# A four-layer graph network on one core: the outer message of the first layer mapped before its three components are made

## What was changed

The message tile holds the 64 factors `w2 * ms` instead of their products with the three components of the direction. It is transposed in three parts instead of four: the scalars; the factors with the x component of the 64 other vector entries; and the y and z components of those. Two block-diagonal weights, 128 x 64 each, map the second and third part. ScalarE copies the four results of 32 columns into a new tile `products`. Two new VectorE steps at the end of `leaky` multiply the mapped factors by the unit vector and add the x, y and z results into `gate_v`. The normalized direction goes to a new tile `unit` instead of back into `attr`. The store of the values and that of the tops go one round later, and the direction's load waits for `ln2_step`.

```diff
     "lin_s": (97, 128), "lin_v": (128, 32), -> "lin_s": (97, 128), "lin_vx": (128, 64), "lin_vyz": (128, 64),
...
@@ messages @@
-            outer = chain.did(dve.tensor_tensor(view(0, C0), w[:, :, 64:128], es, ALU.mult).then_inc(chain.sem, 1))
+            factor = view(0, C0) if outer_to is not None else m[:, :, 97:161]
+            outer = chain.did(dve.tensor_tensor(factor, w[:, :, 64:128], es, ALU.mult).then_inc(chain.sem, 1))
...
-            dve.wait_ge(chain.sem, chain.after(outer))
-            chain.did(dve.tensor_tensor(
-                outer_to, spread(view(0, C0), 2, [P, TILES, 3, C0]),
-                spread(e1[:, :, 0:3], 3, [P, TILES, 3, C0]), ALU.mult).then_inc(chain.sem, 1))
+            if outer_to is not None:
+                dve.wait_ge(chain.sem, chain.after(outer))
+                (the same operation)
@@ edge_logits @@
-            steps = 2 + 8 + 4
+            steps, leaky_steps = 2 + 7 + 4, 5
-                mid, mid_t = two("mid", [P, TILES, 97 + 3 * P], own=own), sb("mid_t", [P, 4, CHUNK], own=own)
+                mid, mid_t = two("mid", [P, TILES, 97 + 2 * P], own=own), sb("mid_t", [P, 3, CHUNK], own=own)
+                unit = [sb(f"unit_{k}", [P, TILES, 6], own=own) for k in range(4)]
+                products, outer_v = two("products", [P, TILES, P], own=own), sb("outer_v", [P, TILES, 3, C1], own=own)
... load_vectors
-                        sp.wait_ge(mid_step.sem, mid_step.after((s.g - 3) * steps))
+                        sp.wait_ge(ln2_step.sem, ln2_step.after((s.g - 3) * 2))
... store_values
-                        sp.wait_ge(val_sb.sem, val_sb.after(2 * s.g + 2))
+                        sp.wait_ge(leaky_step.sem, leaky_step.after((s.g + 1) * leaky_steps))
...
-                                          (store_values, 6), (store_tops, 7)])
+                                          (store_values, 7), (store_tops, 8)])
... PE messages_t
-                        for k in range(4):
-                            pe.wait_ge(agg_sb.sem, agg_sb.after(4 * s.g + k - 1))
+                        for k in range(3):
+                            pe.wait_ge(agg_sb.sem, agg_sb.after(3 * s.g + k - 1))
... PE values
-                            cut, to = slice((2 * r + t) * P, (2 * r + t + 1) * P), 224 * t
+                            cut, to = slice((2 * r + t) * P, (2 * r + t + 1) * P), 256 * t
                             pe.matmul(psum[:, 3, to:to + 128], mid_t[0:97, 0, cut], W("lin_s"), start=True, stop=True)
-                            for i in range(3):
-                                last = pe.matmul(psum[:, 3, to + 128 + 32 * i:to + 160 + 32 * i],
-                                                 mid_t[:, 1 + i, cut], W("lin_v"), start=True, stop=True)
+                            pe.matmul(psum[:, 3, to + 128:to + 192], mid_t[:, 1, cut], W("lin_vx"), start=True, stop=True)
+                            last = pe.matmul(psum[:, 3, to + 192:to + 256], mid_t[:, 2, cut], W("lin_vyz"), start=True, stop=True)
... ACT values
-                            act.wait_ge(leaky_step.sem, leaky_step.after((s.g - 1) * 3))
+                            act.wait_ge(leaky_step.sem, leaky_step.after((s.g - 1) * leaky_steps))
...
-                        act.activation(gate_v[s.slot][:, two_, 64:].rearrange("p t (c i) -> p t i c", i=3),
-                                       ps[:, :, 128:].rearrange("p t (i c) -> p t i c", i=3), ACT.Copy) \
-                            .then_inc(val_sb.sem, 1)
+                        act.activation(products[s.slot][:, two_, :], ps[:, :, 128:], ACT.Copy).then_inc(val_sb.sem, 1)
... DVE ln2
-                            attr[s.quad][:, :, 1:6], attr[s.quad][:, :, 1:6],
+                            unit[s.quad][:, :, 1:6], attr[s.quad][:, :, 1:6],
                             spread(stats[s.slot][:, 52:56], 2, [P, TILES, 5]), ALU.mult).then_inc(chain.sem, 1))
... DVE leaky
+                        of, shape = products[s.slot], [P, TILES, 3, C1]
+                        k = chain.did(dve.tensor_tensor(
+                            outer_v[:], spread(of[:, :, 0:C1], 2, shape),
+                            spread(unit[s.quad][:, :, 1:4], 3, shape), ALU.mult).then_inc(chain.sem, 1))
+                        dve.wait_ge(values_out[s.slot].sem, values_out[s.slot].after(s.half))
+                        dve.wait_ge(chain.sem, chain.after(k))
+                        chain.did(dve.tensor_tensor(
+                            gate_v[s.slot][:, :, 64:].rearrange("p t (c i) -> p t i c", i=3), outer_v[:],
+                            of[:, :, C1:].rearrange("p t (i c) -> p t i c", i=3), ALU.add).then_inc(chain.sem, 1))
...
-    "lin_v": L0["lin_wv"]
+    "lin_vx": diagonal(L0["lin_wv"][0:64], L0["lin_wv"][64:128]), "lin_vyz": diagonal(L0["lin_wv"][64:128], L0["lin_wv"][64:128])
```

More of the change, by code:

```diff
@@ L50 @@
     "offsets": (128, 224),
-    "lin_s": (97, 128), "lin_v": (128, 32), "adot": (128, 64),
+    "lin_s": (97, 128), "lin_vx": (128, 64), "lin_vyz": (128, 64), "adot": (128, 64),
     "proj_s": (128, 128), "proj_b": (128, 256), "proj_v": (128, 128),
@@ L75 @@
     ("adot", (0, 128), 0.4), ("mean_cols", (0, 128), 1.0 / 64),
-    ("lin_v", (0, 64), S3), ("lin_v", (96, 128), S3 / float(np.sqrt(2.0))),
+    ("lin_vx", (0, 64), S3), ("lin_vx", (96, 128), S3 / float(np.sqrt(2.0))),
+    ("lin_vyz", (32, 64), S3 / float(np.sqrt(2.0))), ("lin_vyz", (96, 128), S3 / float(np.sqrt(2.0))),
     ("f2_s", (0, 128), 0.5), ("f2_v", (0, 128), 0.5),
@@ L363, in messages @@
             dot = chain.did(dve.tensor_tensor(view3(1)[:, :, 0], view3(1)[:, :, 0], view3(1)[:, :, 2], ALU.add).then_inc(chain.sem, 1))
-            dve.wait_ge(chain.sem, chain.after(outer))
-            chain.did(dve.tensor_tensor(
-                outer_to, spread(view(0, C0), 2, [P, TILES, 3, C0]),
-                spread(e1[:, :, 0:3], 3, [P, TILES, 3, C0]), ALU.mult).then_inc(chain.sem, 1))
+            if outer_to is not None:
+                dve.wait_ge(chain.sem, chain.after(outer))
+                chain.did(dve.tensor_tensor(
+                    outer_to, spread(view(0, C0), 2, [P, TILES, 3, C0]),
+                    spread(e1[:, :, 0:3], 3, [P, TILES, 3, C0]), ALU.mult).then_inc(chain.sem, 1))
             dve.wait_ge(chain.sem, chain.after(dot))
@@ L1128, in load_vectors @@
                     def load_vectors(s):
-                        precompute(sp, mid_step.after((s.g - 3) * steps), var2_step.after((s.g - 1) * 4))
+                        precompute(sp, ln2_step.after((s.g - 3) * 2), var2_step.after((s.g - 1) * 4))
                         sp.wait_ge(ready.sem, 1)
-                        sp.wait_ge(mid_step.sem, mid_step.after((s.g - 3) * steps))
+                        sp.wait_ge(ln2_step.sem, ln2_step.after((s.g - 3) * 2))
                         sp.wait_ge(var2_step.sem, var2_step.after((s.g - 1) * 4))
@@ L1150, in store_values @@
                     def store_values(s):
-                        precompute(sp, val_sb.after(2 * s.g + 2))
+                        precompute(sp, leaky_step.after((s.g + 1) * leaky_steps))
                         sp.wait_ge(ready.sem, 1)
-                        sp.wait_ge(val_sb.sem, val_sb.after(2 * s.g + 2))
+                        sp.wait_ge(leaky_step.sem, leaky_step.after((s.g + 1) * leaky_steps))
                         sp.dma_start(values_dram[bass.ds(s.g * CHUNK, CHUNK), :].rearrange("(t p) c -> p t c", p=P),
@@ L1273, in values @@
                         if r == 0:
-                            pe.wait_ge(agg_sb.sem, agg_sb.after(4 * s.g + 4))
+                            pe.wait_ge(agg_sb.sem, agg_sb.after(3 * s.g + 3))
                         pe.wait_ge(val_sb.sem, val_sb.after(2 * s.g + r))
                         for t in range(2):
-                            cut, to = slice((2 * r + t) * P, (2 * r + t + 1) * P), 224 * t
+                            cut, to = slice((2 * r + t) * P, (2 * r + t + 1) * P), 256 * t
                             pe.matmul(psum[:, 3, to:to + 128], mid_t[0:97, 0, cut], W("lin_s"), start=True, stop=True)
-                            for i in range(3):
-                                last = pe.matmul(psum[:, 3, to + 128 + 32 * i:to + 160 + 32 * i],
-                                                 mid_t[:, 1 + i, cut], W("lin_v"), start=True, stop=True)
+                            pe.matmul(psum[:, 3, to + 128:to + 192], mid_t[:, 1, cut], W("lin_vx"), start=True, stop=True)
+                            last = pe.matmul(psum[:, 3, to + 192:to + 256], mid_t[:, 2, cut], W("lin_vyz"), start=True, stop=True)
                         last.then_inc(val_mm.sem, 1)
                     def logits(s):
-                        precompute(pe, leaky_step.after((s.g + 1) * 3), logit_sb.after(s.g))
+                        precompute(pe, leaky_step.after(s.g * leaky_steps + 3), logit_sb.after(s.g))
                         pe.wait_ge(ready.sem, 1)
-                        pe.wait_ge(leaky_step.sem, leaky_step.after((s.g + 1) * 3))
```

(27 more changed lines are left out.)

## The program it belongs to

```python
ms = src_s[edge_src] + dst_s[edge_dst]                  # 64 scalars
mv = src_v[edge_src] + dst_v[edge_dst]                  # 32 vectors
h = silu(_ln(edge_scalars @ rw1 + rb1, rg1, rbe1))
h = silu(_ln(h @ rw2 + rb2, rg2, rbe2))
w1, w2, w3, w4, w5 = split(h @ rw3 + roff, [64, 128, 160, 192], axis=1)
rhat = edge_vec * rsqrt(sum(square(edge_vec), -1, keepdims=True) + 1e-12)
Y1 = SQ3 * rhat
o0a, o0b = w1 * ms, w4 * (einsum('eud,ed->eu', mv, Y1) / SQ3)
o1a = (w2 * ms)[:, :, None] * Y1[:, None, :]            # outer: 64 x 3
o1b = w3[:, :, None] * mv                               # 32 x 3
o1c = w5[:, :, None] * (cross(mv, Y1[:, None, :]) / SQ2)
ds, dv = concatenate([o0a, o0b], 1), concatenate([o1a, o1b, o1c], 1)
ls, lv = ds @ lin_ws + lin_bs, einsum('nud,uk->nkd', dv, lin_wv)
alpha, vs, vv = ls[:, :64].reshape(e, 8, 8), ls[:, 64:], lv
a = einsum('ehk,hk->eh', _smooth_leaky(alpha), alpha_dot)
# then a softmax of a over the edges of one destination, and sums of vs and vv
```

## Where the time went without the edit

| | |
|---|---|
| time, median of 3 | 9507.53 us (9492.58 to 9517.57) |
| profiled execution | 9513.68 us, span 9511.8 us |
| PE, PEld busy | 6964.3 us (73%), 6127.7 us (64%) |
| DVE, ACT, POOL busy | 6349.0 us (67%), 4182.1 us (44%), 5118.0 us (54%) |
| 1200 to 1600 us (logits stage): PE, DVE, ACT, POOL | 342.85, 285.82, 190.21, 299.39 us |

### Its profile

The page is one execution under the profiler, slowest core; times in us unless marked ns, Lnnn a source line. Parts: engine busy times, 40 slices in busy tenths (PEclk is TensorE's granted clock), DMA queues, the critical chain, the costliest instruction groups (busy, mean ns, idle before and its releaser), DMA issues. The chain is left out here.

```text
span 9511.8 us, 187507 instructions
## 1 busy us (share of the span) xinstructions
PE 6964.3 (73%) x43168; PEld 6127.7 (64%) x43168; DVE 6349.0 (67%) x22528; ACT 4182.1 (44%) x9729; POOL 5118.0 (54%) x4620
## 2 busy tenths in 40 slices
PE   3666888887333578778799966699955558999655
PEld 2444666666333477777688866588854447999554
DVE  4655777766433488888766667666656666777677
ACT  1333444444111244444444467644445554444344
POOL 3555777776232344444355568655545554444677
PEclk8777887878555699999899989899977779999655
DMA  6764232322666432233245456544444443444455
GB/s 116 141 134 91 76 78 74 79 72 70 122 118 121 91 91 91 91 91 91 85 125 127 124 182 213 179 121 126 123 125 140 141 140 112 119 120 119 135 158 156
DMA packets 1020135, 1119.52 MB, mean 118 GB/s; under 512 B 493014, under 2 KB 681270, under 8 KB 1019664
## 3 DMA queue, kind: packets, MB, share of 16 engines
q1 hardware_dynamic: 837664, 812.91, 32.1%
q0 software_dynamic: 182144, 303.59, 13.2%
HBM read 650.50 MB, written 465.65 MB: 117 GB/s over the span
## 5 line engine op out<-in xcount | busy, mean ns | idle before, releaser
L639 POOL DMA_INDIRECT agg<-seg_rows,edge_idx x1568 | 1539.4, 982 | 890.5 <-issue 615.4
L440 POOL DMA_INDIRECT erow<-e_rows,edge_idx x1176 | 1242.9, 1057 | 1232.9 <-issue 1132.7
L688 POOL TENSOR_TENSOR stats<-stats,power 128x8 f32<-128x8 f32 (+1 forms) x588 | 755.9, 1286 | 1120.0 <-DVE stats L1804 344.8
L389 PE MATMUL banks<-w_all,xt 128*128 128x128 f32 (+1 forms) x2352 | 552.5, 372 | 600.8 <-DVE y_more L915 192.1
L475 PEld LDWEIGHTS banks<-seg,mid 128*128 128x128 f32 x7840 | 932.0, 194 | 15.4
L475 PE MATMUL banks<-seg,mid 128*128 128x128 f32 x7840 | 933.2, 277 | 0.0
L389 PEld LDWEIGHTS banks<-w_all,xt 128*128 128x128 f32 x2352 | 432.8, 249 | 690.5 <-issue 674.4
L523 ACT ACTIVATE mid_t<-banks 128x512 f32<-128x512 f32 x980 | 585.2, 597 | 316.0 <-PE banks L475 311.3
L392 PE MATMUL banks<-w_all,xt 128*128 128x128 f32 x3528 | 652.2, 337 | 0.0
L392 PEld LDWEIGHTS banks<-w_all,xt 128*128 128x128 f32 x3528 | 614.5, 253 | 0.0
L487 PE MATMUL banks<-w_all,mid_t 128*128 128x161 f32 (+1 forms) x2352 | 584.3, 330 | 2.8 <-ACT res L528 2.8
(11 more groups left out here) (261 smaller groups left out, 19525.5 us busy)
## 6 DMA issues: line engine op xcount, KB each, us to landing
dst_row<-in_dst_flat SPq DMA_DIRECT2D x392, 256.0 KB
x_rows<-xo SPq DMA_DIRECT2D x294, 324.0 KB
xin<-x_rows SPq DMA_DIRECT2D x294, 324.0 KB
e_rows<-ets SPq DMA_DIRECT2D x294, 322.0 KB
xin<-in_x SPq DMA_DIRECT2D x196, 324.0 KB
seg_rows<-res SPq DMA_DIRECT2D x196, 322.0 KB
seg_rows<-res SPq DMA_DIRECT2D x98, 384.0 KB
seg_rows<-res SPq DMA_DIRECT2D x98, 338.0 KB
```

What stands on the lines that cost most here:

```text
L389: pe.matmul(flat[:, to + k * cols:to + (k + 1) * cols], of[:, k * P:(k + 1) * P], W(w_s), start=True, stop=True)
L440: pool.indirect_dma_start(erow[s.quad][:, t, 0:EROW], None, table, bass.IndirectOffsetOnAxis(idx[s.slot][:, t:t + 1], 0),).then_inc(rows_i ...
L639: pool.indirect_dma_start(agg[s.quad][:, t, 0:SUM_COLS[layer]], None, seg_rows[layer], bass.IndirectOffsetOnAxis(idx[s.slot][:, t:t + 1], ...
L688: pool.tensor_tensor(st[:, at + n:at + 2 * n], st[:, at:at + n], power[:, 0:n], ALU.pow) \
```

## Timing with the edit

Slower: a run takes 9.5% more time than it did.

The changed kernel took 10407.29 us (median of 8, 10382.43 to 10419.3), the kernel before 9503.45 us beside it; the ratio is 1.0946 with a 95% interval of 1.093 to 1.0962. The forecast was 9435 us.

What follows compares the result with a forecast made beforehand. In the logits stage GpSimd (14.0 us a chunk, full clock) and TensorE (19.6 us, half clock) were taken to alternate as limits; 0.9 us less a chunk, 88 us in 98 chunks, minus some 15 us, gave 9435 us, range 9370 to 9505.

Steps and rivals of the forecast that it cites:

- The last VectorE step now waits for the store of the values: Logits stage: this wait for the store two chunks back, with an earlier clock fall, takes some 15 us off the gain.
- GpSimd sets the pace at full clock, 14.0 us: Logits stage at full clock: eight gathers with gaps, 11.7 us, plus roots, 2.3 us, bound a chunk; the change leaves them.
- VectorE gets two steps of 0.56 us for one of 0.95 us, so the message chain hardly moves: Logits stage, VectorE: the message loses a 0.95 us operation, two of about 0.56 us come behind the logits; little net effect.
- With the clock's share unchanged: Logits stage: with 44% of time still at half clock, a chunk takes 15.1 us, 0.9 us less.
- a half-clock chunk fall by 2.9 us, from 19.6 to 16.7 us: Logits stage, TensorE never idle: fewer loads and matmuls save 1.9 us, four fewer transposes 1.2 us; wider outputs return a little.
- The worry that the clock would fall sooner: Logits stage: less TensorE work inside GpSimd's 14.0 us may lower the clock sooner; shares the 15 us allowance.
- a gain of 73 us: Whole kernel: 88 us saved in 98 logits-stage chunks, less some 15 us, leaving about 9435 us.

## Looking back

### Why the prediction was wrong

**The main cause of the loss, which the forecast didn't weigh, is the round of the stores.** The change moved two stores, of the running maximum with its logits and of the values, one round later. Each tile has two buffers, so the next writer, ScalarE, needs the store of two chunks back, and that store now comes in the writer's own round, in SyncE's queue behind an index load that waits for VectorE's message. Message, store, eviction, linear map, leaky part and next message then run one after another: 25.9 us a chunk in place of 15.3. With both stores put back and all the new arithmetic kept, the kernel took 9445.22 us, 962 us less than the changed kernel's 10407.29 us. The kernel before with the store of the tops a round later, and nothing else, took 10730.8 us (one run) against 9483.22 us. That the wait comes from the place behind the index load is read from the timeline, where the queue goes on 0.2 us after the message; no run moved the store ahead of that load within its round.

**The two loops hide each other.** The store of the tops put back alone left 9763.29 us, with ScalarE waiting 6.9 us a chunk for the store of the values. The store of the values put back alone gave 10386.45 us, no clear difference to 10407.29 us with neither back. The first loop hid the second; counted after it, the second is worth 9763 - 9445 = 318 us.

**"The last VectorE step now waits for the store of the values": the right store, the wrong waiter and size.** The forecast gave up 15 us for this and the clock together and put the move of the other store, that of the tops, at nothing. The two moves cost 962 us: this term is the step of the forecast that failed. The waiter is ScalarE's first copy of the results, which kept its wait for the store and comes before the VectorE step.

The Trainium skill, page "DMA: Bandwidth & Descriptors", section "Anatomy of one DMA — SWDGE (gpsimd) path", states for a DMA on GpSimd's path a fixed cost of about 2 us, most of it the confirmation that the last byte has been written. This store was issued by SyncE, another path, and took as long: issued at 2006.44 us, it released ScalarE's copy at 2008.41 us, 1.97 us later, for 16 KB. That is the smaller part of the 9.6 us that ScalarE waits; 5.1 us of them pass before VectorE's message ends, and 2.6 us go to the issues ahead of the store.

**"GpSimd sets the pace at full clock, 14.0 us": borne out.** The sum was the mean durations of eight gathers with their gaps, 11.7 us, and of the roots, 2.3 us. In 46 of 92 rounds of the kernel before, GpSimd took 14.06 us on average from one start of the roots to the next, and waited 0.09 us of that for VectorE; in the other 46 it took 17.01 us and waited 3.11 us. With both stores in their old rounds and the two new VectorE steps cut to 6 elements, 73 of 92 rounds took 13.93 us on average, and the stage 14.2 us a chunk. So no more than about 1.3 of the 15.3 us a chunk could be saved without making GpSimd's own work shorter.

**"VectorE gets two steps of 0.56 us for one of 0.95 us, so the message chain hardly moves": this is the step that lost the remaining gain.** The old operation stood in the message; the new ones stand behind the logits' inputs, where the second radial part and the running maximum of the same round and the norms of the next wait for them. With both stores in their old rounds, the full steps (548 and 683 ns) gave a ratio of 0.9958 to the kernel before, the cut ones (157 and 169 ns) 0.9722: 2.3 us a chunk for 0.9 us of work. The granted clock in the stage was 0.70 with the full steps and 0.81 with the cut ones. How 0.9 us become 2.3 us is not shown: a lower clock makes TensorE's part of a round longer, and no run here separates that from the longer round that may have lowered the clock. TensorE wasn't idle for longer with the full steps, 142 of 800 us against 169 us.

**"With the clock's share unchanged": false.** The forecast let a half-clock chunk fall by 2.9 us, from 19.6 to 16.7 us, and left the share of such chunks as it was. With both stores back, chunks with a mean clock from 0.60 to 0.69 took 16.6 us on average, in the kernel before 17.6 us, so, as far as these stand for half-clock chunks, the start was put too high and the fall was 1.0 us. The start took TensorE to be never idle in such a chunk, from one stretch of 10 us; it was idle for 2.1 us of the 17.6. But such chunks were 62 of 96 against 32 of 97. The worry that the clock would fall sooner was right in direction, but less TensorE work alone doesn't lower it: with the same TensorE work and the VectorE steps cut there were 21 of 96, and the clock was 0.81. The lower clock and the new VectorE steps are thus one loss and not two.

**A gain of 1.2 to 1.6% came from elsewhere, and nothing in the forecast had it.** 44 small VectorE instructions added to the setup of the kernel before took it from 9485.52 to 9343.51 us, a ratio of 0.9838; the changed kernel is 117 us shorter outside the logits stage. In the changed kernel VectorE's program is 44 instructions longer ahead of a node layer's loop, and that loop no longer waits for its instructions.

The loss in parts, each a difference of ratios times 9500 us: the two stores, 1.0946 - 0.9958, about +939 us; the place of the code, 0.9838 - 1, -154 us; the new VectorE steps, 0.9958 - 0.9722, +224 us; the rest of the new arithmetic, 0.9722 / 0.9838 - 1, about -110 us. That these give the measured loss again is no check, since each part starts where another ends. They take for granted that the place of the code is worth the same in every kernel, and the last two hold with the stores in their old rounds. Without the stores and the place of the code, the new arithmetic cost about 115 us where the forecast had a gain of 73 us. The last part is near that forecast, but it leaves the new VectorE steps out, so the nearness is chance.

### What to carry to other kernels

In a software pipeline with n buffers, a store at distance d and the next writer of the buffer at distance w meet in the same round when d = w + n. Then the writer waits for the store, and for whatever stands ahead of it in its queue; for each store that moves, count d against w + n, and look at what its queue waits for in that round. Work moved from one place of an engine to another is not priced by its duration: ask which loop passes through the new place. Whether an engine sets the pace is read from its own rounds and its waits in them, not from the time between two instructions of another engine. And before a difference outside the changed stage is put down to the change, look at the instruction fetches of both traces.

### What the runs showed of the hardware

A VectorE loop of 268 instructions, between 7000 and 7900 us of the kernel before, fetched its instructions again in each round: 110 packets on the instruction queue, and 144.0 us of idle time in 22 rounds, 6.5 us each. The same loop 44 instructions further on in the program fetched 9 packets in 850 us and showed no such wait. Where a loop lies in the program, not only how long it is, decides this.

The Trainium skill, page "Runtime: NRT & Kernel Launch", section "Instruction fetch mechanics", states that most engines hold two blocks of 256 instructions each, and that a taken branch to an instruction outside them stalls for a fetch. By that page an estimate is that 268 instructions lie in two blocks or in three, by where they begin. The trace agrees that the same loop stalls in one place and not in another; which blocks it touched, no run here shows.

The granted clock of TensorE followed neither the amount of its work nor the share of time in which it was busy. From 1200 to 2000 us it was 0.80 in the kernel before, with TensorE busy 85% of the time; 0.59 with the same work and the store of the tops a round later, busy 60%; 0.64 in the changed kernel, busy 51%; 0.70 with less work and both stores back, busy 82%; and 0.81 with the same smaller work and the new VectorE steps cut, busy 79%. The longer loop brought it down in one case and the full VectorE steps in another; by what rule, no run here shows.
